# Iterated matrix square root on eight cores: x also read by columns, a new order of the work, and fewer transposes on TensorE

**Profiler page.** The page is one execution under the profiler, slowest core; times in us unless marked ns, Lnnn a source line. Parts: engine busy times, 40 slices in busy tenths (PEclk is TensorE's granted clock), DMA queues, the critical chain, the costliest instruction groups (busy, mean ns, idle before and its releaser), DMA issues.

```text
span 357.4 us, 9450 instructions; the slowest of 8 cores (350.7 to 357.4 us)
## 1 busy us (share of the span) xinstructions
PE 346.1 (97%) x2770; PEld 342.1 (96%) x2770; DVE 258.8 (72%) x644; ACT 207.0 (58%) x476; POOL 171.0 (48%) x142
## 2 busy tenths in 40 slices
PE   6899999999899999999999999999999999999994
PEld 5789999999899999999999999999999999999994
DVE  5779898989978966798759967597678238413816
ACT  1234886859553794738764694659864540864050
POOL 0122540516873776643955558635965534713200
PEclk9559999999998888988889898898888988988999
DMA  6870021111347436633366414433272423130304
GB/s 165 227 198 1 3 54 37 46 47 32 78 116 215 108 88 184 170 97 76 75 185 173 103 48 130 122 95 83 65 189 60 104 56 106 50 87 16 106 0 117
DMA packets 46704, 34.95 MB, mean 98 GB/s; under 512 B 5312, under 2 KB 38080, under 8 KB 46656
## 3 DMA queue, kind: packets, MB, share of 16 engines
q1 hardware_dynamic: 46656, 34.36, 36.6%
HBM read 8.39 MB, written 8.39 MB: 47 GB/s over the span
## 4 chain that ended last, share of the span: by engine, by line
PE 89%; DVE 4%; issue 2%; DMA 2%; POOL 1%; ACT 1%; SPq 0%; DVEq 0%; ACTq 0%; POOLq 0%
PE bank L1344 84%; PE bank L1339 3%; DMA x_sb<-x 2%; DVE x_sb L935 1%; DVE p_t L906 1%; POOL a_n L412 1%; DVE p_n L913 1%; PE bank L1439 1%; SPq L332 0%; PE bank L1330 0%; ACT a_n L524 0%; DVE blocks_a L843 0%; DVE zq_n L923 0%; PE bank L1335 0%; DVE stats L737 0%
## 5 line engine op out<-in xcount | busy, mean ns | idle before, releaser
L425 POOL TENSOR_TENSOR p_n<-blocks_p,eye_pd 32x512 f32<-32x512 f32 x44 | 55.7, 1267 | 46.2 <-DVE blocks_p L843 41.1
L412 POOL TENSOR_TENSOR a_n<-a_n,eye_p 128x512 f32<-128x512 f32 x32 | 40.2, 1272 | 58.9 <-DVE blocks_a L843 36.8
L1344 PE MATMUL bank<-p_n,p_t 128*128 128x128 f32 x512 | 67.2, 292 | 0.1
L1344 PEld LDWEIGHTS bank<-p_n,p_t 128*128 128x128 f32 x512 | 64.8, 208 | 0.5 <-issue 0.4
L412 POOL TENSOR_TENSOR w_n<-w_n,eye_p 128x512 f32<-128x512 f32 x32 | 40.0, 1275 | 35.3 <-PE bank L1339 21.0
L524 ACT ACTIVATE a_n<-x_sb,a_bias,a_scale 128x128 f32<-128x128 f32 x120 | 48.2, 489 | 6.7 <-DVE a_bias L795 6.6
L445 POOL TENSOR_TENSOR x_sb<-x_sb,y_t 128x512 f32<-128x512 f32 x28 | 34.8, 1273 | 20.4 <-ACT y_t L565 20.2
L928 DVE SCALAR_TENSOR_TENSOR p_t<-bank,eye 128x512 f32<-128x512 f32 x32 | 22.0, 690 | 30.0 <-PE bank L1344 29.9
L553 ACT ACTIVATE v_t<-bank 128x512 f32<-128x512 f32 x32 | 19.1, 597 | 37.4 <-PE bank L1344 37.2
L541 ACT ACTIVATE y_t<-bank 128x512 f32<-128x512 f32 x32 | 19.0, 595 | 34.8 <-PE bank L1344 34.2
L906 DVE TENSOR_TENSOR p_t<-bank,eye_pt 128x512 f32<-128x512 f32 x32 | 21.6, 681 | 22.4 <-PE bank L1344 22.3
(11 more groups left out here) (74 smaller groups left out, 600.1 us busy)
## 6 DMA issues: line engine op xcount, KB each, us to landing
x_sb<-x SPq DMA_DIRECT2D x32, 256.0 KB, 5.8
out<-x_sb SPq DMA_DIRECT2D x32, 256.0 KB, 2.9
p_n<-blocks_p SPq DMA_DIRECT2D x112, 64.0 KB, 2.0
a_t<-blocks_a SPq DMA_DIRECT2D x84, 64.0 KB, 2.0
w_t<-blocks_w SPq DMA_DIRECT2D x72, 64.0 KB, 2.0
```

The costliest lines, as they stand in the source:

```text
L412: return nc.gpsimd.tensor_tensor(tile[:, bs(b)], tile[:, bs(b)], on_batch(eye_p1), ALU.add)
L425: return nc.gpsimd.tensor_tensor(dst[rows, i], blocks_p[rows, i], eyes, ALU.add)
L1344: ins = nc.tensor.matmul(into[:, i], lhs_t(m), rhs(m), start=True, stop=True)
```

**Starting point.**

| what | value |
|---|---|
| time, median of 3 runs | 338.59 us (338.38 to 339.56) |
| span of the profiled execution, slowest core (core 5) | 357.4 us |
| spans of the 8 cores in it, granted clock | 350.7 to 357.4 us, 0.896 to 0.930 |
| PE (TensorE) busy | 346.1 us, 97%, 2770 instructions |
| DVE (VectorE) busy | 258.8 us, 72%, 644 |
| ACT (ScalarE) busy | 207.0 us, 58%, 476 |
| POOL (GpSimd) busy | 171.0 us, 48%, 142 |
| DMA | 46704 packets, 34.95 MB |
| chain that ended last | PE 89%, DVE 4%, issue 2%, DMA 2% |

**Task.**

```python
x = ...                                  # (32, 32, 128, 128) float32
v = group_norm(x, groups=16)             # a group is 2 neighbouring matrices: mean and variance over both
normA = sqrt(sum(v * v, axis=(1, 2)))    # one per matrix
Y, Z = v / normA, I
for _ in range(5):
    T = 0.5 * (3 * I - Z @ Y)
    Y = Y @ T
    Z = T @ Z
out = x + Y * sqrt(normA)
```

**Modification.**

1. The host hands x over twice: by rows (`x`, now laid out [step, row, matrix, column], so that a partition reads 2 KB in one piece where it read 512 bytes) and by columns (`x_t`). The output has the first layout.
2. A transposed is no longer made from A. ScalarE scales `x_t` into `a_t` from step 1 on, as it scales x into `a_n`; in step 0 TensorE transposes the raw x before the statistics are known (`xt`). The block transposes, square copies and square moves of A are gone.
3. `BY_PE` shrinks: P and W of step 1 and P2 of step 1 go by squares now.
4. The diagonals are added elsewhere: POOL shifts A after `aa` and W after `ww`, instead of before them; Z and Q have tiles of their own.
5. bn_stats takes two matrices at once, and the scales of the output are made for two steps at once.
6. Every engine has a new, fully written out order, in which batches of different products alternate; each turn names its bank.

```diff
-        BY_PE = dict(a={0}, p={0, 1}, w={0, 1}, p2={0, 1, last})
+        BY_PE = dict(p={0}, w={0}, p2={0, 7})
...
+            def load_t(s, b):
+                if s >= 2:
+                    sp.wait_ge(y2_ps, done(s - 2, b))
+                sp.dma_start(a_t[s % 2][:, bs(b)], x_t[s, :, bs(b)]).then_inc(xt_loaded[s % 2][b], 16)
...
+            def a_shift(s, b):
+                pool.wait_ge(aa_ps, done(s, b))
+                shift(a_n[s % 2], b, eye_shift).then_inc(a_shifted, 1)
...
+            def make_a_t(s, b):
+                act.wait_ge(*small_at(chain_of(s, b), BIAS_MADE))
+                if s == 0:
+                    act.wait_ge(xt_ps, done(0, b))
+                else:
+                    act.wait_ge(xt_loaded[s % 2][b], 16 * len(range(2 - s % 2, s + 1, 2)))
+                for i, m in enumerate(mm(b)):
+                    src = bank_of("xt", 0, b)[:, i] if s == 0 else a_t[s % 2][:, m]
+                    ins = nc.scalar.activation(a_t[s % 2][:, m], src, ACT.Identity,
+                                               scale=a_scale[:, s % 2, m:m + 1], bias=a_bias[:, s % 2, m:m + 1])
+                ins.then_inc(at_ready, 1)
...
-                for m in range(g * GROUP_MATS, (g + 1) * GROUP_MATS):
-                    nc.vector.bn_stats(stats[:, s % 2, m], x_sb[:, s % SLOTS, m]).then_inc(chain_sem(chain_of(s, b), "stats_done"), 1)
+                pair = x_sb[:, s % SLOTS, g * GROUP_MATS:(g + 1) * GROUP_MATS]
+                nc.vector.bn_stats(stats[:, s % 2, g], pair.rearrange("p m j -> p j m")).then_inc(chain_sem(chain_of(s, b), "stats_done"), 1)
...
             def aa(s, b):
                 into = claim("aa", s, b)
-                if by_pe("a", s):
-                    pe.wait_ge(at_ready, pe_transposes_of("a", s, b))
-                elif b == 0:
-                    pe.wait_ge(a_copied, squares_of("a", s, len(DIAGONAL)))
-                    pe.wait_ge(at_moved, squares_of("a", s, len(OFF_DIAGONAL) * MOVES))
-                pe.wait_ge(a_p1_ready, done(s, b))
-                products(into, b, lambda m: a_n[s % 2][:, m], lambda m: t_of(a_t[s % 2], m), aa_ps)
+                pe.wait_ge(*an_done(s, b))
+                pe.wait_ge(at_ready, done(s, b))
+                products(into, b, lambda m: a_n[s % 2][:, m], lambda m: a_t[s % 2][:, m], aa_ps)
...
-            keep_warm(16)
-            mean_product(0)
-            keep_warm(5)
-            mean_product(1)
-            keep_warm(5)
-            sq_product(0)
-            keep_warm(8)
-            sq_product(1)
-            mean_product(2)
-            keep_warm(8)
-            at(0, 0)
-            sq_product(2)
-            aa(0, 0)
+            keep_warm(10)
+            xt(0, 0)
+            mean_product(0)
+            xt(0, 1)
+            mean_product(1)
+            sq_product(0)
+            for b in range(2, 4):
+                xt(0, b)
+            sq_product(1)
+            mean_product(2)
+            keep_warm(5)
+            sq_product(2)
+            keep_warm(6)
+            aa(0, 0)
```

More of the change, by code:

```diff
@@ L377, in _ @@
+            for b in range(4):
+                load_t(1, b)
+            for b in range(4):
+                load(2, b)
+            for b in range(4):
+                load(3, b)
+            for b in range(4):
+                load(4, b)
+            for b in range(4):
+                load_t(2, b)
+            move_p(1)
+            for b in range(4):
+                load_t(3, b)
+            move_w(1)
             move_p(2)
-            move_a(3)
-            for b in every:
+            for b in range(2):
@@ L398, in _ @@
-            for b in every:
-                store(last, b)
+            load_t(4, 0)
+            store(0, 2)
+            move_p2(1)
+            store(0, 3)
+            for b in range(1, 4):
+                load_t(4, b)
+            for b in range(4):
+                load(5, b)
+            move_p(3)
+            move_w(2)
+            for b in range(3):
+                store(1, b)
+            load_t(5, 0)
+            store(1, 3)
+            load_t(5, 1)
+            move_p2(2)
+            for b in range(2, 4):
+                load_t(5, b)
@@ new lines, in _ @@
+            load(6, 0)
+            move_w(3)
+            move_p(4)
+            for b in range(1, 4):
+                load(6, b)
+            for b in range(3):
+                store(2, b)
+            move_p2(3)
+            store(2, 3)
+            for b in range(4):
+                load_t(6, b)
+            for b in range(4):
+                load(7, b)
+            move_w(4)
+            move_p(5)
+            for b in range(3):
+                store(3, b)
+            move_p2(4)
+            for b in range(4):
+                load_t(7, b)
@@ new lines, in _ @@
+            w_shift(0, 0)
+            w_shift_over(0, 0)
+            p_square(1, 1)
+            w_shift(0, 1)
+            w_shift_over(0, 1)
+            p_square(1, 2)
+            w_shift(0, 2)
+            w_shift_over(0, 2)
+            p_square(1, 3)
+            w_shift(0, 3)
+            for b in range(4):
+                a_shift(2, b)
+            a_shift_over(2, 3)
+            for k in range(4):
+                p_square(2, k)
+            x_plus_y5(0, 0)
+            w_shift(1, 0)
@@ new lines, in _ @@
+            x_plus_y5(0, 1)
+            w_shift(1, 1)
+            x_plus_y5(0, 2)
+            w_shift(1, 2)
+            x_plus_y5(0, 3)
+            w_shift(1, 3)
+            a_shift(3, 0)
+            a_shift_over(3, 0)
+            for k in range(4):
+                p2_square(1, k)
+            for b in range(1, 4):
+                a_shift(3, b)
+            a_shift_over(3, 3)
+            for k in range(4):
+                p_square(3, k)
+            for b in range(3):
+                x_plus_y5(1, b)
@@ new lines, in _ @@
+            w_shift(2, 0)
+            x_plus_y5(1, 3)
+            for b in range(1, 4):
+                w_shift(2, b)
+            w_shift_over(2, 3)
+            for k in range(4):
+                p2_square(2, k)
+            for b in range(4):
+                a_shift(4, b)
+            a_shift_over(4, 3)
+            for k in range(4):
+                p_square(4, k)
+            x_plus_y5(2, 0)
+            w_shift(3, 0)
+            x_plus_y5(2, 1)
+            w_shift(3, 1)
+            x_plus_y5(2, 2)
@@ new lines, in _ @@
+            w_shift(4, 1)
+            x_plus_y5(3, 3)
+            for b in range(2, 4):
+                w_shift(4, b)
+            w_shift_over(4, 3)
+            for k in range(4):
+                p2_square(4, k)
+            for b in range(4):
+                a_shift(6, b)
+            a_shift_over(6, 3)
+            for k in range(4):
+                p_square(6, k)
+            for b in range(2):
+                x_plus_y5(4, b)
+            w_shift(5, 0)
+            x_plus_y5(4, 2)
+            w_shift(5, 1)
@@ new lines, in _ @@
+            x_plus_y5(4, 3)
+            for b in range(2, 4):
+                w_shift(5, b)
+            w_shift_over(5, 3)
+            for k in range(4):
+                p2_square(5, k)
+            for b in range(4):
+                a_shift(7, b)
+            a_shift_over(7, 3)
+            for k in range(4):
+                p_square(7, k)
+            for b in range(2):
+                x_plus_y5(5, b)
+            w_shift(6, 0)
+            x_plus_y5(5, 2)
+            w_shift(6, 1)
+            x_plus_y5(5, 3)
@@ L503, in _ @@
+            for b in range(2, 4):
+                w_shift(6, b)
+            w_shift_over(6, 3)
+            for k in range(4):
+                p2_square(6, k)
+            w_shift(7, 0)
+            x_plus_y5(6, 0)
+            for b in range(1, 4):
+                w_shift(7, b)
+            for b in range(1, 4):
+                x_plus_y5(6, b)
         @block.scalar
@@ new lines, in _ @@
+            make_a_n(2, 0)
+            make_a_t(2, 0)
+            make_a_n(2, 1)
+            make_a_t(2, 1)
+            make_a_n(2, 2)
+            make_a_t(2, 2)
+            make_a_n(2, 3)
+            make_a_t(2, 3)
+            y2_copy(1, 0)
+            v_copy(0, 0)
+            y2_copy(1, 1)
+            w_copy(1, 0)
+            y2_copy(1, 2)
+            w_copy(1, 1)
+            y2_copy(1, 3)
+            for b in range(2, 4):
+                w_copy(1, b)
+            w_square(1, 0)
@@ new lines, in _ @@
+            p2_beside(1, 2)
+            y2_copy(2, 2)
+            p2_beside(1, 3)
+            w_copy(2, 0)
+            y2_copy(2, 3)
+            roots(6)
+            for b in range(1, 3):
+                w_copy(2, b)
+            make_a_n(4, 0)
+            w_copy(2, 3)
+            make_a_n(4, 1)
+            make_a_t(4, 0)
+            make_a_n(4, 2)
+            v_copy(1, 0)
+            w_square(2, 0)
+            v_copy(1, 1)
+            w_square(2, 1)
+            y4_copy(1, 0)
+            w_square(2, 2)
@@ new lines, in _ @@
+            v_copy(1, 2)
+            w_square(2, 3)
```

(272 more changed lines are left out.)

2019 lines of the change are left out of this document (1003 added, 1016 removed), and 75 rows, old and new, of tables (W4_SCALE, order).

**Estimate beforehand.** The prediction took TensorE to bound the kernel nearly everywhere, its time being instruction count times rate plus head and tail. Sum: 338.6 - 5.7 (fewer transposes) - 2 (head) = 331 us, range 325.5 to 336.5 us.

**Outcome.** Run time went up by 9.0%.

| | before | changed |
|---|---|---|
| time, median | 339.06 us (6 runs, 338.38 to 339.56) | 369.07 us (6 runs, 368.18 to 371.06) |
| ratio | | 1.090, interval 1.084 to 1.095 |
| profiled execution: spans by core | 350.7 to 357.4 us | 357.7 to 367.0 us (time 368.5 us) |
| its granted clock by core | 0.896 to 0.930 | 0.907 to 0.911 on die 0, 0.976 to 0.981 on die 1 |
| PE busy, instructions | 346.1 us, x2770 | 344.8 us, x2701 |

A forecast was written before the change was run, and what follows sets the result against it.

The forecast's parts named there:

- Nothing new stalls TensorE, since VectorE is relieved: Whole kernel: the 331 us holds if nothing new stalls TensorE; VectorE, 28 of 30 us busy early, loses work.
- The statistics are halved in number: VectorE's statistics: claimed to be halved in number, part of its relief; no time of their own was given.
- Fewer transposes save TensorE's time: Early stage: 64 transposes removed at 0.112 us, 7.2 us less, perhaps 1.5 us of it in the head; 16 added while waiting.
- The head gets 2 us shorter: Before the first aa at 16.35 us: about 1 us from replaced work, perhaps 1 us from a shorter first load.
- The load of 7.14 us that was to shorten: In the head: taken as the first load, it may shorten by 1 us in longer pieces.
- The other side: ScalarE's scalings would stall TensorE, 345 us: ScalarE, 32 us busy in 40: two us of stall in each of seven steps would end at 345 us; held unlikely.

**Why the prediction was wrong.**

It forecast 331 us and the kernel takes 369. Spans below are those of the slowest core with a granted clock of 0.96 or above, medians over the executions: 337 us before, 361 us after.

- **Nothing new stalls TensorE, since VectorE is relieved.** This step failed, and it holds most of the miss. VectorE's busy time did fall, from 258.8 to 231.9 us, but busy time doesn't say what stands in front of what, and TensorE's idle time rose from 14 to 34 us (core 4). The main cause is the statistics and scale work of steps 2 to 7 in VectorE's in-order queue: left out of the changed kernel, the time is 340.7 us and the span falls by 22 us (361 to 339), while the kernel before gains only 2 to 3 us from the same removal (336.2 us). So some 19 of the 30 us are this work as the changed kernel has it, and not its amount. Of the 22 us, the chain of small instructions behind the statistics (means, scales, output scales) is worth 16, and the statistics without it 6.
- **How the work gets to TensorE.** Two links show in the traces. VectorE's evictions come late: q_n by up to 4.4 us, behind ten small instructions and a row of block transposes and evictions; z_n by 4.2 us, after VectorE had stood idle for 4.9 us at statistics whose x had been loaded late. And a_bias comes late for ScalarE, which waits 15.2 us for it in all (6.6 before). With the output scales alone left out the span falls by 6 to 9 us, while the waits for a_bias hardly do (15.5 to 13.0 us), so that part goes over the evictions; how the rest divides wasn't tested. That the place in the queue is what hurts is read from the traces and from the kernel before, where the same work costs little; it wasn't shown by an order that is better: moving three such places by hand gained nothing and brought a new wait of 6.0 us. The other things that the change does to this work (statistics of two matrices at once, output scales for two steps at once, another order of the loads) weren't put back one by one.
- **The statistics are halved in number.** They are, but one takes 418 ns where it took 272, so their busy time fell only from 29.5 to 25.1 us (core 4).
- **POOL's work beside the chain.** Five output scale instructions took 1.4 us with POOL idle in the kernel before, and 4.1 us in the changed kernel, three of them ending within 0.06 us of the end of a POOL instruction of 1.26 us. The Trainium skill, "SBUF — State Buffer", section "SBUF: two separate sides", says that a VectorE instruction with two SBUF inputs and a GpSimd instruction that reads SBUF lock a shared pair of ports against each other, each for its whole length; the trace agrees: 0.97 to 1.13 us beside POOL, and 0.19 us for one of the same width that began in a pause of POOL. It isn't what sets the two kernels apart: the kernel before has such stretches too (the same five in 3.3 us beside a POOL addition), and its small instructions add up to 63 us against 49 (core 4). What the changed kernel would gain with POOL out of the way wasn't tested.
- **Fewer transposes save TensorE's time.** The count was right: 48 transposes less on balance, and 21 idle ones less in the head, make 2701 instructions of 2770, and where nothing holds TensorE up it does 269 in 30 us as before. But the saving is only worth something while TensorE is the limit, and in much of the changed kernel it isn't: from 160 to 200 us it does 276 instructions in 40 us at a mean clock of 0.91, where it did 322 before at 0.87.
- **The head gets 2 us shorter.** It got 0.3 us shorter (the first aa at a mean of 15.8 us over the cores instead of 16.1). The load of 7.14 us that was to shorten was the fourth and not the first; VectorE's first statistics, which wait for the first load, start at 5.3 to 7.1 us where they started at 4.1 to 4.7.
- **The other side: ScalarE's scalings would stall TensorE, 345 us.** The kind of danger was right, the engine in the main wrong. With the four scalings of a batch replaced by one instruction ScalarE is 28 us less busy and the span is 358 us, 3 us less than the changed kernel's. The danger was real, though: the kernel before with the scalings of x by columns in its old order takes 349 to 351 us, 11 us more, because in its early steps TensorE waits 2.2 to 3.0 us, three times, for copies that ScalarE makes after 8 to 16 scalings in a row. In the loop the same kernel keeps TensorE full (356 instructions in 40 us) with ScalarE busy for 34 us of 40.
- **The clock.** The range had no room for a lower clock. Some 6 us of the 30 are the slowest cores, at about 0.9 in every timed execution of the changed kernel. Why this kernel meets it each time wasn't settled; variants of both kernels met it in some of their executions, and others in none. Filling the longest gaps with idle transposes kept the clock at 0.986 and above in the profiled execution and brought 2 us of span at most.
- **What stays open.** Without the small work the changed kernel still takes 340.7 us and not 331: TensorE waits there for y_t (3.2 us), for the squares of P by DMA (2.2 us) and for x at the start (2.3 us), and its other parts weren't taken apart. P, W and P2 of step 1 by squares weren't tested alone, and TensorE's alternating order only against the new queues of the others, where the old grouping was 17 us worse.

**What to carry to other kernels.**

An engine whose busy share falls can still hold up the one that bounds the kernel: when the orders of in-order queues are rewritten, read for each eviction what stands in front of it, and how long that takes beside what the other engines do then. The same small work cost 22 us in one order and 2 to 3 us in another. An instruction that waits for a load holds up every eviction behind it, too (4.9 us here). A piece of a chain of waits is not always the item that one takes it for: check which load it is before a gain is booked on it. A change of order is a change of all queues together: one engine's order put back alone made this kernel 17 us slower still, and three places mended by hand moved the waits elsewhere.

**What the runs showed of the hardware.**

- Small VectorE instructions with two SBUF inputs (128x16 to 128x32) took 0.17 to 0.19 us with POOL idle, and 0.97 to 1.13 us while a POOL addition of 1.26 us ran, ending within 0.06 us of its end.
- After a wait of 4.35 us eight PE instructions took 1.94 us instead of 1.06; the granted clock had fallen from 2.4 to 1.2 GHz (a mean of 0.53 of full speed over the 1.9 us).
- Two cores of a die can be at a mean granted clock of about 0.91 while the other two, at 0.964, end 7 to 8 us earlier (367.6 and 367.9 us against 361.0 and 359.7).
- ScalarE was busy for 34 of 40 us while TensorE was busy for 39.86 of them.
- bn_stats over two matrices (128x256) took 418 ns, over one (128x128) 272 ns.
